# Banded attention overlapped with the feed-forward units on either side, and its scores issued ahead of its values

**Profiler page.** How to read it: one execution, slowest core, us unless ns; L and a number is a source line. 1 busy time by engine, 2 the same in 40 slices (tenths; PEclk the granted TensorE clock), 3 DMA queues, 4 the chain that set the end, 5 groups by cost and what they waited for, 6 DMA issues and landing times.

```text
span 3267.0 us, 71002 instructions
## 1 busy us (share of the span) xinstructions
PE 2917.2 (89%) x20799; PEld 1440.6 (44%) x20799; DVE 2409.2 (74%) x4455; ACT 2090.1 (64%) x4155; POOL 1510.3 (46%) x1660
## 2 busy tenths in 40 slices
PE   6759999999999999995545489999999999999993
PEld 5534444444444444442334334444444444444431
DVE  4548888888888888881566478888888888888852
ACT  2317777777777777773455337777777777777770
POOL 2154555554444455532443254554444455555515
PEclk9969999999999999997566579999999999999996
DMA  3144555555555555541000154555555555555522
GB/s 101 46 110 112 127 126 126 123 126 123 125 121 123 122 123 126 127 94 44 12 28 25 34 136 116 128 126 121 126 121 121 122 123 123 127 126 124 124 70 69
DMA packets 257429, 344.98 MB, mean 106 GB/s; under 512 B 63642, under 2 KB 208558, under 8 KB 238894
## 3 DMA queue, kind: packets, MB, share of 16 engines
q1 hardware_dynamic: 257326, 343.62, 44.0%
HBM read 220.25 MB, written 87.30 MB: 94 GB/s over the span
## 4 chain that ended last, share of the span: by engine, by line
PE 82%; issue 6%; POOL 5%; DVE 3%; DMA 2%; ACT 1%; SPq 1%; POOLq 0%; ACTq 0%; DVEq 0%
PE bank L957 22%; PE bank L976 21%; PE bank L983 21%; PE bank L899 3%; PE bank L933 3%; PE bank L919 3%; PE bank L930 2%; PE bank L908 2%; PE bank L1020 1%; ACT pt L1159 1%; PE bank L1033 1%; POOL rstd L606 1%; DVE negm L1342 1%; POOL arena L698 1%; PE bank L1009 1%
## 5 line engine op out<-in xcount | busy, mean ns | idle before, releaser
L1342 DVE TENSOR_REDUCE negm<-bank 128x1 f32<-128x512 f32 x3072 | 1907.6, 684 | 439.3 <-PE bank L976 437.7
L1159 ACT ACTIVATE pt<-bank 128x512 f32<-128x512 f32 x3072 | 1667.0, 595 | 620.0 <-PE bank L983 579.3
L976 PE MATMUL bank<-arena 96*128 96x512 bf16 x3072 | 1179.5, 385 | 12.5 <-DMA arena<-parts_between 5.6
L983 PE MATMUL bank<-arena 99*128 99x512 bf16 x3072 | 1168.1, 381 | 11.0 <-ACT pt L1159 7.0
L957 PE MATMUL bank<-pt,va 128*32 128x512 f32 x6144 | 766.7, 603 | 0.0
L673 POOL TENSOR_TENSOR qparts<-qh,unit 128x512 bf16<-128x512 f32 x96 | 99.8, 1039 | 953.1 <-ACT qh L1168 953.0
L983 PEld LDWEIGHTS bank<-arena 99*128 99x128 bf16 x3072 | 297.1, 97 | 501.5 <-ACT pt L1159 381.7
L976 PEld LDWEIGHTS bank<-arena 96*128 96x128 bf16 x3072 | 300.0, 98 | 448.4 <-issue 305.6
L957 PEld LDWEIGHTS bank<-pt,va 128*32 128x32 f32 x6144 | 158.0, 109 | 290.8 <-issue 290.0
L686 POOL TENSOR_TENSOR o_low<-o_low,rcp_rows 128x512 f32<-128x512 f32 x96 | 123.0, 1281 | 132.7 <-DMA rcp_rows<-reciprocals_between 132.7
L899 PE MATMUL bank<-nodes,wqk 128*128 (+2 forms) x576 | 142.3, 332 | 41.2 <-DMA wqk<-projections 41.2
(11 more groups left out here) (162 smaller groups left out, 2770.1 us busy)
## 6 DMA issues: line engine op xcount, KB each, us to landing
arena<-parts_between SPq DMA_DIRECT2D x192, 384.0 KB, 5.5
arena<-parts_between SPq DMA_DIRECT2D x192, 256.0 KB, 5.7
parts_between<-qparts SPq DMA_DIRECT2D x96, 384.0 KB, 8.2
parts_between<-kparts SPq DMA_DIRECT2D x96, 384.0 KB, 2.5
xv<-nodes SPq DMA_DIRECT2D x102, 256.0 KB, 2.3
arena<-parts_between SPq DMA_DIRECT2D x192, 128.0 KB, 6.6
rcp_rows<-reciprocals_between SPq DMA_DIRECT2D x768, 32.0 KB, 1.8
wqk<-projections SPq DMA_DIRECT2D x96, 129.0 KB, 2.1
```

The source lines that it names most:

```text
L976: mm(s_ring[((r * H + h) * C + c) % S_BANKS][:, :], stack_q[r][0:ROWS, h, c * P:(c + 1) * P], stack_k[r][0:ROWS, h, :], start=True, stop=T ...
L983: mm(t_ring[c % T_BANKS][:, :], stack_k[tr_][0:ROWS + PARTS, th, c * P:(c + 1) * P], stack_q[tr_][0:ROWS + PARTS, th, :], start=True, stop ...
L1159: nc.scalar.activation(pt[:, keep(c, tr_, th), :], t_ring[c % T_BANKS][:, :], ACT.Exp, scale=float(DH) ** -0.5).then_inc(exp_done, 1)
L1342: nc.vector.tensor_reduce(out=negm[:, r, c, h:h + 1], in_=s_ring[((r * H + h) * C + c) % S_BANKS][:, :], op=ALU.max, axis=AX.X, negate=Tru ...
```

**Old kernel.**

| what | us |
| --- | --- |
| median of three runs | 3257.53 |
| the profiled execution's own time | 3268.78 |
| its span in the trace | 3267.0 |
| TensorE busy | 2917.2 (89%) |
| VectorE busy | 2409.2 (74%) |
| ScalarE busy | 2090.1 (64%) |
| GpSimd busy | 1510.3 (46%) |

**Reference program.**

```python
x = x + attn_a(layernorm(x), k, v, scale, ...)        # x: 8 x 512 x 128
x = x + ffn(layernorm(x), ...)
x = x + attn_b(layernorm(x), Wq, Wk, Wv, Wo, slopes)  # banded: 16 heads, |i - j| <= 16
x = x + ffn(layernorm(x), ...)                        # the same weights again

def ffn(inputs, ...):                 # six nodes, each a full attention with 8 heads over 512 tokens
    nodes = {-1: inputs}
    for c in range(6):
        q, k, v = (ew[c, j] * (nodes[source_j] @ We[edge_j] + be[edge_j]) for j in range(3))
        nodes[c] = act_w[c] * mha(q, k, v, Wq[c], Wk[c], Wv[c], Wo[c]) + q
    return layernorm_with_gain(nodes[5])

def attn_b(x, ...):
    scores = q @ k.T / sqrt(8) + slopes * (i - j), masked outside the window
    return (softmax(scores) @ v) @ Wo.T
```

**Change tried.** The banded loop is cut into `first`, `second`, `head`, `middle` and `tail`, which `run` calls between the last steps of the first pass and the first steps of the second. Buffers are re-laid so that the pieces don't overlap with what the pass still holds, and rows 0 and 1 get their own PSUM banks. Inside a batch TensorE issues the scores of a half ahead of the values of the half before it, and `project` after `project_outputs`. The fills of the `stack_k` rows go from GpSimd to VectorE, as do the edge biases. The cut diff:

```diff
+        y_banks = [bank[0], bank[4]] + [misc] * (B - 2)
+        xt_banks = [bank[1], bank[6]] + [misc] * (B - 2)
+        q_banks = [bank[2], bank[5]] + [bank[6]] * (B - 2)
...
+        def banded_around(pieces):
+            first, second, head, middle, tail = pieces
+            def after_first(v):
+                if v == UNITS - 1 and first:
+                    first()
+                if v == UNITS and second:
+                    second()
+                if v == UNITS + 1:
+                    head(0)
+                if v == UNITS + 2:
+                    middle(0)
+                if v == UNITS + 3:
+                    tail(0)
+            def in_between():
+                for b in range(1, B - 1):
+                    head(b)
+                    middle(b)
+                    tail(b)
+                head(B - 1)
+            def after_second(v):
+                if v == -2:
+                    middle(B - 1)
+                    tail(B - 1)
+                    head(B)
+                if v == -1:
+                    middle(B)
+                    tail(B)
+                    head(B + 1)
+            return after_first, in_between, after_second
...
@@ SyncE
+                    if f and isinstance(u, int) and u < RING:      # load_stacks
+                        sp.wait_ge(w_full, 2 * B)
+                        if u:
+                            sp.wait_ge(wo_full, 2 * B)
+                            sp.wait_ge(w_turned, 4 * B)
...
@@ GpSimd
-                def first(v):
-                    if v == -AHEAD:
-                        pool.wait_ge(k_split, UNITS * f + 1)
-                        for i in range(RING):
-                            nc.gpsimd.memset(stack_k[i][ROWS:ROWS + PARTS, :, :], 1.0).then_inc(stack_ones, 1)
...
-            for i in range(2):
-                nc.gpsimd.tensor_copy(bias_edge[i], ...).then_inc(b_edges, 1)
...
+            def first_gain(v):          # inside step UNITS, after the split of the maxima
+                if v != UNITS:
+                    return
+                root("y", 0, 1e-6, 1)
+                ...
+                gain(0)
+                root("x", 0, 1e-5, 0)
...
@@ TensorE
+            def first():
+                pe.wait_ge(s_free, C * H * UNITS)
+                node_to_tokens(0)
+            def second():
+                turn_inputs(0)
+                pe.wait_ge(wb_in, 32)
+                project(0)
+            def head(b):
+                if b == 0:
+                    pe.wait_ge(exp_done, C * H * UNITS)
+                    pe.wait_ge(b_zero, 3)
+                    windowed_scores(0, 0)
+                    pe.wait_ge(o_low_out, UNITS)
+                    pe.wait_ge(o_high_out, UNITS)
+                    project_values(0)
+                    node_to_tokens(1)
                 if live_b(b):
-                    windowed_scores(b, 0)
+                    windowed_scores(b, 1)
                 if live_b(b - 1):
                     windowed_values(b - 1, 1)
                 if live_b(b - 2):
...
                     to_width(xn_out, side_bank).then_inc(xo_full, 1)
-                if live_b(b):
-                    windowed_scores(b, 1)
+            def middle(b):
                 if live_b(b - 1):
                     outputs_to_width(b - 1)
                 if live_b(b + 1):
-                    pe.wait_ge(y_out, b + 2)
-                    pe.wait_ge(bx_done, b + 2)
-                    to_width(xn, misc).then_inc(xt_full, 1)
-                    project(b + 1)
+                    turn_inputs(b + 1)
                 if live_b(b - 1):
                     project_outputs(b - 1)
                 if live_b(b + 1):
+                    project(b + 1)
                     project_values(b + 1)
+            def tail(b):
+                if b == 0:
+                    pe.wait_ge(nd_out, UNITS)
                 if live_b(b + 2):
                     node_to_tokens(b + 2)
+                if live_b(b) and live_b(b + 1):
+                    windowed_scores(b + 1, 0)
                 if live_b(b):
                     windowed_values(b, 0)
...
+            def after_second_(v):
+                after_second(v)
+                if v == -1:
+                    pe.wait_ge(w_free, QUAD * 2 * B)
+                    pe.wait_ge(ot_out, B)
+                    pe.wait_ge(b_x, B)
+                    pe.wait_ge(xo_out, B)
+            ffn(0, after_first)
+            in_between()
+            ffn(1, closing(step, after_second_))
...
@@ VectorE
+                def after(v):
+                    i = {-AHEAD: 0, 0: 1, 1: 2}.get(v)
+                    if i is not None:
+                        dve.wait_ge(k_split, UNITS * f + 1)
+                        ...
+                        nc.vector.memset(stack_k[i][ROWS:ROWS + PARTS, :, :], 1.0).then_inc(stack_ones, 1)
...
+            def first():
+                node_measured(0)
+                dve.wait_ge(wb_in, 32)
+                for i in range(2):
+                    nc.vector.tensor_copy(bias_edge[i], ...).then_inc(b_edges, 1)
+                gained(0)
+                ...
+                input_measured(0)
+                input_normalised(0)
```

More of the change, by code:

```diff
@@ L153, in carve_nodes @@
             return view.rearrange(f"p ({' '.join(names)}) -> p {' '.join(names)}", **dict(zip(names, shape)))
+        tokens = lambda t: t.rearrange("p (c d) -> p c d", c=C)
+        xb = [tokens(carve_nodes(S)) for i in range(4)]
+        xy, xn = tokens(carve_nodes(S)), tokens(carve_nodes(S))
         bias = carve_nodes(QUAD, KW)
@@ L157, in hybrid_kernel @@
         wb_all = carve_nodes(4, D)
-        ptb = [carve_nodes(QUAD, BLOCKS * KW) for i in range(2)]
         on, ot = carve_nodes(S), carve_nodes(S)
@@ L161, in hybrid_kernel @@
         head_cols, head_parts, head_of_col = carve_nodes(QUAD), carve_nodes(QUAD), carve_nodes(QUAD, QUAD)
+        kpad = [carve_nodes(2 * WIN + S) for i in range(2)]
+        xtp = carve_nodes(2 * WIN + S)
+        vc = carve_nodes((BLOCKS + 1) * QUAD * DB)
+        qsb = carve_nodes(S)
+        assert at[0] <= 3 * B * S
+        at[0] = 3 * B * S
+        ptb_odd = carve_nodes(QUAD, BLOCKS * KW)
         assert at[0] <= (SLOTS - 1) * B * S
@@ L164, in hybrid_kernel @@
         qbd = [carve(BLOCKS, QUAD, QB) for i in range(2)]
+        assert at[0] <= H * S
         vbd = [carve((BLOCKS + 1) * QUAD, VB) for i in range(2)]
[L166 to L170, removed]
+        sc_odd = carve(QUAD, S)
+        assert at[0] <= RING * H * S
+        ptb = [pt[:, 0:8, :].rearrange("p (g a) s -> p g (a s)", g=QUAD), ptb_odd]
+        sc = [pt[:, 8:12, :], sc_odd]
         wqt, wkt, wvt, wot = (wb_all[:, i, :] for i in range(4))
[L172 to L175, removed]
         ndb = [xv, qh, kh]
@@ L284, in capped, with run @@
             return u + n if not isinstance(u, int) else max(0, min(u + n, UNITS))
-        def run(eng, step, between=None, after_first=None):
+        def run(eng, step, after=None):
             for v in range(-AHEAD, FIRST):
                 step(v, v % RING)
-                if after_first:
-                    after_first(v)
+                if after:
+                    after(v)
             with eng.Fori(0, LOOPS) as i:
@@ L296, in run @@
                 step(v, v % RING)
-                if between:
-                    between(v)
+                if after:
+                    after(v)
+        def banded_around(pieces):
[27 more added lines that the diff above has]
+            return after_first, in_between, after_second
         def back(v, h, lag, r):
@@ L345, in run_b, with closing @@
                 step(b, b % 3)
-        def closing(step):
+        def closing(step, start=None):
             first = {UNITS: (-1, 0), UNITS + 1: (1, 2, 3), UNITS + 2: (4,), UNITS + 3: (5, 6, 7, 8)}
-            def between(v):
+            def after(v):
+                if start:
+                    start(v)
                 for b in first.get(v, ()):
                     step(b, b % 3)
-            return between
+            return after
         def out_row(h):
@@ L450, in load_v @@
                     sp.wait_ge(k_parts_st, 16 * (UNITS * f + u + 1))
+                    if f and isinstance(u, int) and u <= FIRST:
+                        sp.wait_ge(y_full, B)
+                        sp.wait_ge(node_st, 16 * (B + (u + 1 if u < FIRST else B)))
                     sp.dma_start(xv[:, :], node_at((c + 1) // 2 * B + b)).then_inc(ld_v, 16)
@@ L545, in load_x, with first_loads, stores @@
                 sp.dma_start(xb[b % 4], tok(xd, b)).then_inc(x_ins[b % 3], 16)
[L547 to L554, removed]
+            def first_loads(v):
+                if v != UNITS - 2:
+                    return
+                sp.wait_ge(v_full, UNITS)
+                sp.wait_ge(kh_full, UNITS)
+                sp.wait_ge(k_split, UNITS)
+                load_node(0)
+                load_x(0)
+                sp.dma_start(bias, bd.rearrange("p (g k) -> p g k", g=QUAD)).then_inc(wb_in, 16)
```

(179 more changed lines are left out.)

84 lines of the change are left out of this document (50 added, 34 removed).

**Estimate beforehand.** Feed-forward loops were taken as TensorE-bound; the time at stake lay at the seams with banded attention and in its batches, paced by waits between engines. 40 + 42 + 25 + 8 = 115 us off 3257.5 gave 3143 us, range 3105 to 3195.

**Outcome.** New time over old: 0.9754, so faster.

The changed kernel takes 3175.47 us (median; 3174.41 to 3178.44) against 3256.16 us before, a ratio of 0.9754 with a 95% interval of 0.9737 to 0.977: 81 us less. Its profiled execution has a span of 3176.6 us. That of the kernel before was 11 us above its own median, so the two traces differ by 90 us where the medians differ by 81.

The account below looks back on a forecast made before the run.

Parts of the forecast that it names:

- this term: Banded batches: issuing scores first fits them into VectorE's 52.0 us of waiting for scores; 42 us off over the stage.
- the inputs' chain: Banded batches: as the 27.3 us output-projection wait shrinks, the inputs' turn, project and copy end last; no separate size.
- First seam: First pass's last node evictions to first banded scores: preparation beside the last exponentials gives back about 40 of 64 us.
- Second seam: Last banded copy to second pass's pace: projections of units 0 and 1 inside the last batch; net 25 us off.
- The fills: Start of the first feed-forward pass: the GpSimd fills leave it, another 8 us off.
- The feared coupling: Both seams: in-order queues couple the programs, lengthening seams beyond the reordering's gain; about 3275 us, chance of slower 0.04.

**Why the prediction was right, and where a step failed.**

The forecast was 115 us off in four terms; 81 us came. Faster was right and the time lay in the range, but at its slower side, since two of the four terms failed and a fifth gain was not seen.

**Main cause.** The largest part is the order in which TensorE issues its work inside a banded batch: with the old order put back alone the kernel takes 3220.9 us against 3175.5, and the batches 264.7 us instead of 220.1. The step said that TensorE first waits for VectorE's transposes of the exponentials, computes values, and only then the next scores, which VectorE waits for. A batch of the kernel before shows it (start, us, engine, line, what, idle before; L1410 is the transposes, L1033 the values, L1020 the scores, L1391 VectorE's scaling of them):

```profile
1675.58 2.48 DVE L1410 STREAM_TRANSPOSE nodes<-pt 128x512 f32<-128x512 f32 x4
...
1678.48 2.15 PE L1033 MATMUL bank<-arena,nodes 128*32 128x36 f32 x128 [9.69 <-issue]
...
1683.35 3.69 PE L1020 MATMUL bank<-arena 32*128 32x64 f32 x64
...
1687.18 2.48 DVE L1391 SCALAR_TENSOR_TENSOR pt<-bank,nodes 128x512 f32<-128x512 f32 x4 [5.60 <-PE bank L1020]
```

TensorE idles up to 9.7 us ahead of the values. The profile names no releaser for this wait; the values start 0.4 us behind the end of the transposes, whose semaphore they wait for. VectorE's waits for scores came to 52.0 us in 220. With the scores first TensorE spends that wait on them. Forecast for this term 42 us, measured 44 in the trace and 45 in time. That the gain at the output projection would be given back by the inputs' chain (turn, project, copy) was right too: VectorE's wait for the output projection fell from 27.3 to 2.7 us, and 17.3 us of waits for the next row's node transposes, which stand behind that chain in TensorE's queue, were new. With the two projections alone swapped back the kernel was no slower (3165.3 us), so the scores' place gives the whole gain.

**First seam.** This is the way from the last nodes of the first pass to the first banded scores. Forecast 40 us of the 64 us gap; the trace gives 42. The reason given, that the preparation of the first banded row now runs beside the last exponentials, holds only in part, so that the sizes agree is partly luck. With the overlap undone alone, 1243.4 us pass from first node to first scaled scores, against 1216.2 with it and 1258.1 before: 27 us are the overlap. The other 15 come with its pieces even where nothing overlaps: from the last node to the first scaled scores 24.2 us pass instead of 36.3, with loads issued ahead of the last node, bias copies on VectorE beside the normalisation, and scores ahead of the value projection. These three were not timed apart.

**Second seam: mis-sized.** This is the way from the last banded row to the second pass at its pace. The step said 41.5 us less 12 to 15 for the projections of the pass's first units, which now stand inside the last row; that is 26 to 30, and it wrote 25. Last row and filling, from the last scaled banded scores to the second pass's first node, went from 160.2 to 152.3 us: net 8. The last row grew by 18 us (23.7 to 41.2), and the filling shrank by only 25, as two fills on VectorE now stood between its score maxima. Of the 18 us some 5 or 6 come with a granted clock of 0.50 in that row: in four other kernels that do the same there, at 0.61 to 0.66, it takes 35 to 37 us, 12 to 13 more than before, as forecast. With the second overlap undone alone the kernel took 3185.3 us, 10 above. With the fills out of the way the two stages took 137.6 us, which is 23 us below before; 4.5 of these are the last row at the higher clock.

**The fills: wrong in sign.** The fills set three rows of each of the three `stack_k` buffers to 1.0 at the start of a pass. The step said that they leave the start of the first pass, another 8 us. They left GpSimd, where they had held up the splits of unit 1, but they went to VectorE, two of them behind steps 0 and 1, where it takes the score maxima that free TensorE's banks: the filling of pass 1, from GpSimd's zeroing of `rcp_rows` to the first node, grew from 133.7 to 140.7 us. Put back on GpSimd in the first pass they give 133.2 us there and 3166.6 in all; put where their engine has nothing to do, 129.6 us there and 3148.9 in all. So even out of every engine's way they give 4 us there and not 8: the three fills took GpSimd 10.6 us, but with them gone the splits of unit 1 start only 4.5 us earlier (20.4 us behind the zeroing instead of 24.9), as they then wait for ScalarE's copy of the queries. The step took work off one engine's path and did not ask what the other engine was doing at that time. It also priced a fill at its own 3.5 us at most. The four that stood in VectorE's way cost the two fillings 21 us; one of them, read in the trace, stopped TensorE for 4.05 us, and behind it the granted clock was 0.50 instead of 1.00 for 6.6 us. The Trainium skill says this of waits on DMA, in "TensorE: Matmul & The Clock Gate", under "HAM oscillation — how this bites in real kernels": TensorE idles, is throttled, and starts the next work cold. The trace agrees, for a wait on VectorE: 0.50 behind the 4.05 us.

**Not seen.** From the second pass's last exponential to its end the kernel got 5 us shorter (73.6 to 68.9). The change also puts off the last unit's first output piece by one step, in both passes:

```diff
-if (h, c) == (7, 3) and live(v - 3):
+if (h, c) == (7, 3) and live(v - 3) and not (isinstance(v, int) and v == UNITS + 2):
     node(v - 3, r, 0)
+if (h, c) == (0, 0) and isinstance(v, int) and v == UNITS + 3:
+    node(v - 4, (r - 4) % RING, 0)
```

In the second pass a row's transposes stand between the two places. Before (timeline) they waited behind the output product for GpSimd:

```profile
3239.37 0.95 PE L933 MATMUL bank<-o_low,we 128*128 128x176 f32 x2 [8.63 <-POOL o_low L689]
3240.12 1.06 PE L1106 MATMUL bank<-ident,kh 128*128 128x128 f32 x4
```

After, they run 10.9 us ahead of it:

```profile
3141.51 1.09 PE L1225 MATMUL bank<-ident,kh 128*128 128x128 f32 x4 [1.85 <-DMA kh<-nodes]
...
3152.37 0.96 PE L1014 MATMUL bank<-o_low,we 128*128 128x176 f32 x2 [8.54 <-POOL o_low L761]
```

That this gave the 5 us is read from the traces; it was not run alone. The feared coupling, in which the early banded work holds back the first pass's last evictions and reciprocals through the in-order queues, exists but is small. Eight banded loads issued on SyncE between 1456.0 and 1460.8 us hold back the load of a unit's sums, VectorE waits 3.88 us for it, and TensorE then idles 2.42 us. The eviction of the third last node comes 9 us later after the first node than before (1199.2 against 1190.6 us), in which the 5 us of row 0's projections (6 to 7 forecast) are included.

**What to carry to other kernels.**

In an in-order queue, issue what the waiting engine needs next ahead of what must itself wait: here that was worth 45 of 81 us and no work was saved. An overlap of two stages gives back what its pieces add to the chain they are put into, so price both sides: the one at the second pass cost 18 us in the last banded row for 25 in the filling. When a helper operation moves to another engine, look at what that engine does at that very time, and count the clock that TensorE loses behind the gap.

**What the hardware showed that had not been expected.**

A fill of only 3 partitions by 4096 bf16 elements takes 3.47 us on VectorE and 3.51 us on GpSimd, while VectorE copies 128 partitions by 2048 f32 elements twice in 2.33 us. That a fill touches few partitions makes it no shorter: on GpSimd one of 128 partitions by 1024 f32 elements takes 0.95 us, 0.93 ns for each element of a partition, and the one of 3 partitions 0.86 ns. The Trainium skill, "VectorE: DVE Perf Modes", "Zero memsets can be issued as uint32 (trn2)", says that a fill takes one cycle per element whatever the type. On VectorE the trace has long fills of bf16 alone, at 0.85 ns an element (3.47 us over 4096), so no run here shows the rule for another type.

Behind one gap of 4.05 us in a full pipeline the granted clock of TensorE stood at 0.50 instead of 1.00 for 6.6 us of unbroken matmuls. At half the clock some 3.3 us of these are lost, an estimate, so the gap cost nearly twice its length.
